# Reciprocals of the softmax sums spread over the partitions by two DMAs through DRAM

### What is the reference?

```python
scores = jnp.einsum('bsgqd,btgd->bgqst', q, k) * scale          # causal mask, 4 heads a group
attn = jax.nn.softmax(scores, axis=-1)
out = jnp.einsum('bgqst,btgd->bsgqd', attn, v).reshape(b, s, NH * D)
x = _layernorm(x + jnp.einsum('bse,he->bsh', out, weight_proj))
# scan: state = state * exp(dt * A) + (dt * u) * B_t;  y = sum over the states of state * C_t
x = _layernorm(x + (y + D * u) * silu(x))
x = _layernorm(x + relu(x @ W_up.T) @ W_down.T + sum(rw) * (x @ W_expert))
```

### What does the change do?

TensorE no longer transposes the reciprocals and ScalarE no longer copies them. Instead SyncE stores the 128 x 8 reciprocals to a row of DRAM (1,024 elements of 4 bytes, each at its own place) and loads that row to all 128 partitions. The reciprocal itself moves up in VectorE's order, from behind the first normalisation to right behind the first product with C. The loads for B and C are issued one at a time, between the store and the load of the new row and behind them. The kernel's order is otherwise the same.

```diff
+    rz_rows = nc.dram_tensor("rz_rows", (NG, QPG * S), F32, kind="Internal").ap()
...
-            def load_rows(k):
+            def load_b(k):
                 if k >= 2:
                     sp.wait_ge(drive_done, 2 * (k - 2) + 2)
                 sp.dma_start(b_row[:, k % 2, :], quad(0, k)).then_inc(b_loaded[k % 2], 16)
+
+            def load_c(k):
                 if k >= 2:
                     sp.wait_ge(hc_done, 2 * (k - 2) + 2)
                 sp.dma_start(c_row[:, k % 2, :], quad(1, k)).then_inc(c_loaded[k % 2], 16)
+
+            def store_rz(i):
+                sp.wait_ge(rsum_done, i + 1)
+                with nc.allow_non_contiguous_dma(reason="eight columns of sums to one row"):
+                    sp.dma_start(rz_rows[i].rearrange("(k p) -> p k", p=P), rsum[:, i % 2, :]).then_inc(rz_stored, 16)
+
+            def load_rz(i):
+                sp.wait_ge(rz_stored, 16 * (i + 1))
+                if i >= 2:
+                    sp.wait_ge(o_done, 2 * (i - 1))
+                sp.dma_start(rz_sb[:, i % 2, :],
+                             rz_rows[i:i + 1, :].broadcast_to((P, QPG * S))).then_inc(rz_loaded[i % 2], 16)
...
-            load_rows(0)
-            load_rows(1)
+            for k in range(2):
+                load_b(k)
+                load_c(k)
+            store_rz(0)
+            load_rz(0)
...
-            for k in range(2, QUADS):
-                load_rows(k)
-                if k == 12:
+            for s in range(1, NG):
+                store_rz(s)
+                if s + 1 < QUADS:
+                    load_b(s + 1)
+                load_rz(s)
+                if s + 1 < QUADS:
+                    load_c(s + 1)
+                if s == 11:
                     store(0)
...
             def scores_bottom(i, pair):
-                if i and pair == 0:
-                    pe.wait_ge(rz_out, i)
...
-            def inverse_sums(i):
-                pe.wait_ge(rsum_done, i + 1)
-                for k in range(2 * QPG):
-                    m = pe.transpose(rz_ps[:, k * P:(k + 1) * P], rsum[:, i % 2, k:k + 1].broadcast_to((P, P)), ident[:])
-                m.then_inc(rz_ready, 1)
...
-                if i < NG:
-                    inverse_sums(i)
...
-            def rz_copy(i):
-                act.wait_ge(rz_ready, i + 1)
-                if i >= 2:
-                    act.wait_ge(o_done, 2 * (i - 1))
-                act.activation(rz_sb[:, i % 2, :], rz_ps, ACT.Copy).then_inc(rz_out, 1)
...
-                if i < NG:
-                    rz_copy(i)
...
             def normalise_out(i, pair):
                 dve.wait_ge(pv_done, QPG * i + 2 * pair + 2)
-                dve.wait_ge(rz_out, i + 1)
+                dve.wait_ge(rz_loaded[i % 2], 16 * (i // 2) + 16)
...
                     times_c(t0)
+                if i < NG:
+                    invert_sums(i)
                 phases(tail_at(DVE_TAIL, s, "a"))
...
                     normalise_out(j, 0)
-                if i < NG:
-                    invert_sums(i)
```

More of the change, by code:

```diff
@@ L166, in decoder_kernel @@
         s_bot = [s_ps[:, 1 + n, :].rearrange("p (h t) -> p h t", h=2) for n in range(2)]
-        rz_ps = s_ps[:, 1:3, :].rearrange("p c n -> p (c n)")
         in_ps = [pt_ps, t_ps, o_ps, proj_ps]
@@ L193, in decoder_kernel @@
         scores_ready, max_done, exp_done = sem("scores_ready"), sem("max_done"), sem("exp_done")
-        rsum_done, rz_ready, rz_out = sem("rsum_done"), sem("rz_ready"), sem("rz_out")
+        rsum_done, rz_stored = sem("rsum_done"), sem("rz_stored")
+        rz_loaded = [sem(f"rz_loaded{n}") for n in range(2)]
         pt_ready, pt_out, pv_done, o_done = sem("pt_ready"), sem("pt_out"), sem("pv_done"), sem("o_done")
```

### What did one profiled run look like?

The page is one execution under the profiler, slowest core; times in us unless marked ns, Lnnn a source line. Parts: engine busy times, 40 slices in busy tenths (PEclk is TensorE's granted clock), DMA queues, the critical chain, the costliest instruction groups (busy, mean ns, idle before and its releaser), DMA issues.

```text
span 351.8 us, 5528 instructions
## 1 busy us (share of the span) xinstructions
PE 305.3 (87%) x1992; PEld 259.0 (74%) x1992; DVE 267.8 (76%) x332; ACT 221.9 (63%) x586; POOL 68.9 (20%) x99
## 2 busy tenths in 40 slices
PE   4796499998999869999999899999998998991681
PEld 2263389887898758999898799999887987770550
DVE  1959697869689978986849999868499999867012
ACT  2477397796475776686757886866578878214101
POOL 1535101000000240210002512100034121104001
PEclk9899899999899989999999999999999999997556
DMA  7997026473634351837460618375515293350000
GB/s 208 380 344 234 8 89 168 67 188 60 176 54 126 81 167 21 196 67 199 66 176 3 175 26 217 69 202 101 140 44 138 37 229 64 76 103 30 3 0 30
DMA packets 17435, 41.86 MB, mean 119 GB/s; under 512 B 3192, under 2 KB 8576, under 8 KB 17408
## 3 DMA queue, kind: packets, MB, share of 16 engines
q0 software_dynamic: 4032, 14.68, 23.5%
q1 hardware_dynamic: 13376, 26.82, 23.3%
HBM read 25.64 MB, written 1.18 MB: 76 GB/s over the span
## 4 chain that ended last, share of the span: by engine, by line
PE 45%; DVE 11%; POOL 4%; issue 4%; ACT 3%; ACTq 0%; DVEq 0%; POOLq 0%
PE proj_ps L393 9%; PE o_ps L373 5%; PE s_ps L349 4%; PE pt_ps L361 3%; PE s_ps L337 3%; PE t_ps L459 3%; PE w_ps L295 3%; PE w_ps L294 3%; PE w_ps L293 3%; PE t_ps L441 3%; DVE wqkv_f L807 3%; PE o_ps L374 2%; PE s_ps L380 2%; DVE stats L834 2%; POOL shift L1034 1%
## 5 line engine op out<-in xcount | busy, mean ns | idle before, releaser
L807 DVE TENSOR_TENSOR_SCAN wqkv_f<-wqkv_f 128x1024 f32<-128x1024 f32 x32 | 72.4, 2262 | 0.1
L393 PE MATMUL proj_ps<-wp_f,o_sb 128*128 128x256 f32 x256 | 61.3, 383 | 1.2 <-DVE o_sb L787 1.2
L1024 POOL DMA_DIRECT2D y_sb<-wqkv_f x28 | 24.5, 876 | 183.0 <-DVE wqkv_f L816 160.4
L607 ACT ACTIVATE wqkv_f<-dt,a_mat 128x255 f32<-128x255 f32 x128 | 54.2, 502 | 9.6 <-DVE dt L938 6.3
L393 PEld LDWEIGHTS proj_ps<-wp_f,o_sb 128*128 128x128 f32 x256 | 46.7, 193 | 6.9 <-DVE o_sb L787 1.7
L293 PE MATMUL w_ps<-xT_hi,wqkv_hi 128*128 128x256 f16 x154 | 42.0, 273 | 2.9 <-ACT q_sb L555 2.9
L787 DVE TENSOR_TENSOR o_sb<-o_ps,rz_sb 128x512 f32<-128x512 f32 x32 | 22.0, 688 | 28.2 <-PE o_ps L374 27.9
L373 PE MATMUL o_ps<-pt_sb,kv_sb 128*128 128x256 f32 x128 | 39.3, 389 | 4.8 <-ACT pt_sb L586 4.8
L776 DVE TENSOR_REDUCE negmax<-s_ps 128x2 f32<-128x512 f32 (+1 forms) x48 | 31.7, 684 | 13.7 <-PE s_ps L337 12.8
L294 PE MATMUL w_ps<-xT_lo,wqkv_hi 128*128 128x256 f16 x154 | 42.0, 273 | 0.0
L295 PE MATMUL w_ps<-xT_hi,wqkv_lo 128*128 128x256 f16 x154 | 42.0, 273 | 0.0
(11 more groups left out here) (143 smaller groups left out, 565.1 us busy)
## 6 DMA issues: line engine op xcount, KB each, us to landing
y_sb<-wqkv_f POOLq DMA_DIRECT2D x28, 512.0 KB, 6.1
b_row<-bc_rows SPq DMA_DIRECT2D x16, 512.0 KB, 5.8
c_row<-bc_rows SPq DMA_DIRECT2D x16, 512.0 KB, 4.3
wp_f<-in_wpT SPq DMA_DIRECT2D x1, 2048.0 KB, 14.7
wqkv_f<-in_wqkvT SPq DMA_DIRECT2D x2, 768.0 KB, 6.3
wqkv_f<-in_wqkvT SPq DMA_DIRECT2D x1, 1536.0 KB, 8.9
resid<-in_x SPq DMA_DIRECT2D x1, 1024.0 KB, 7.7
out_y<-res SPq DMA_DIRECT2D x4, 256.0 KB, 3.3
```

Of the source, the lines that this page charges most:

```text
L393: m = pe.matmul(proj_ps[:, a * HID:(a + 1) * HID], o_sb[:, h, a * P:(a + 1) * P], wp_f[:, g * QPG + h, :], start=g == h == a == 0, stop=g ...
L607: e = act.activation(decay[:, t % 2, at + 1:at + S], dt[:, j, b * S + 1:(b + 1) * S], ACT.Exp, scale=a_mat[:, j, 2 * m + n:2 * m + n + 1])
L807: dve.tensor_tensor_scan(h_st[:, t % 2, :], decay[:, t % 2, :], drive[:, t % 2, :], 0.0, ALU.mult, ALU.add).then_inc(scan_done, 1)
```

### How fast was the old version?

| | before |
|---|---|
| time, median of 3 runs | 353.17 us (351.1 to 354.35) |
| the profiled execution: its time, its span | 353.59 us, 351.8 us |
| TensorE busy | 305.3 us, 87% of the span |
| VectorE busy | 267.8 us, 76% |
| ScalarE busy | 221.9 us, 63% |
| mean granted clock of TensorE | 0.941 of full speed; 1.00 between 150 and 300 us |
| packets of SyncE's DMA queue | 13,376, 26.82 MB, 23.3% of 16 DMA engines |
| packets of GpSimd's DMA queue | 4,032, 14.68 MB, 23.5% |
| the 128 transposes of the reciprocals (L380) | 18.2 us busy, TensorE idle 8.9 us before them for the reciprocals (L780); 2% of the chain |
| ScalarE's copy of them (L592) | 1.02 us each, 16 of them |

### Faster or slower?

Slower: a run takes 4.0% more time than it did.

| | before | after |
|---|---|---|
| median | 352.13 us (4 runs, 350.11 to 354.35) | 371.91 us (4 runs, 365.05 to 376.35) |
| ratio after to before | | 1.0405, 95% interval 1.0268 to 1.0541: slower |
| the profiled execution: time, span | 353.59 us, 351.8 us | 365.05 us, 363.2 us |
| TensorE busy | 305.3 us | 292.1 us |
| ScalarE busy | 221.9 us | 208.0 us |

The ratio leaves out two of the four executions after, 376.0 and 376.35 us, which ran at a lower granted clock (0.909 and 0.911).

A forecast was written before the change was run, and what follows sets the result against it. TensorE was taken to set the pace mid-kernel, with the chain of waits through its steps. 353.2 less 7 (transposes) less 3 (waits for reciprocals) plus 1 (early reciprocal) gave 344 us, range 338 to 356.

The forecast's parts named there:

- What TensorE and ScalarE save: Mid-kernel: eight transposes (0.87 us a step) leave TensorE's order, ScalarE's 1.02 us copy too; 13.9 us at most, 7 taken.
- 7 us of it on the chain: TensorE's transposes on the chain of waits: the chain's 2% for that line is 5 to 9 us, 7 taken.
- 3 us for its waits: TensorE's waits for the reciprocals, 8.9 us in all, 3.9 in the steady part, go too; 3 us counted.
- What the early reciprocal costs: VectorE's reciprocal, moved ahead by a product, may wait some tenths for the last exponential: 1 us in all.
- That the new row is in time: Store and load of the spread reciprocals, 13 to 14 us together, fit in 18.7 us before the multiply, 5 to spare.
- the price of a packet: New store's 1,024 packets of 4 bytes: 70 ns each from the queue's mean packet, adding 4.5 us an engine.
- the transfers have slack against the added traffic in most steps: Other DMA transfers beside the new store and load: slack in most steps, with no term in the sum.
- The rival named: Store and load take 23 us, multiply 4 us late in fifteen steps, 373 us; slower by over 1% had 0.15.

### Why was the prediction wrong?

The prediction was 344 us (338 to 356), faster by about 9 us; the kernel became slower, 371.9 us against 352.1 (ratio 1.0405, 1.0268 to 1.0541).

**The cause.** The store of the reciprocals to DRAM is 1,024 writes of 4 bytes. It holds up the other transfers on the same 16 DMA engines: in the six us behind one store they moved 42 GB/s, against 184 in a stretch of the kernel before. The serial row of transfers that add the scan's products into y_sb runs through these engines. An add that left within 2 us of a store (seven did) let the next one leave only 11.1 to 13.4 us later; before, it was 6.6 us wherever the next one had to wait. Two adds fall into most steps: before, 2 x 6.1 = 12.2 us in a step of 15 to 19; after, the pair that began at 285.81 us took 20.2 us until the next could begin at 305.97, and that pair 17.8 us, until 323.76. So the row of adds became as long as the step or longer, and the chain went over from TensorE to it. With the same bytes stored in 128 packets of 32 the kernel took 347.6 us; with the tiny packets kept and the adds left out, 345.5 us; with only the store added to the kernel before, 373.0 us. The first two of these show that it takes both, tiny packets and the adds; the third that it takes nothing else of the change. That it is the adds' waiting for each other, and not their traffic, is read from the waits (21 of 28 adds waited for the one before, 4 before the change); no run took the one away without the other.

**What TensorE and ScalarE save: the mechanism was right.** The prediction took 0.87 us a step from TensorE, with 7 us of it on the chain, and 3 us for its waits. TensorE's busy time fell by 13.2 us. Where the spreading is not in the way the kernel gains 1.5% (32-byte packets) to 2.0% (no adds, which may owe some of it to their absence), 5 to 7 us of the 9 forecast. The rest comes back as waits: in the kernel with 32-byte packets TensorE's idle time is 343.2 - 292.2 = 51.0 us against 351.8 - 305.3 = 46.5 before, though the 8.9 us for the reciprocals are gone. Among others it now waits 8.1 us for ScalarE's copies of the transposed exponentials where it waited 4.8.

**What the early reciprocal costs: 1 us was allowed, and none was found.** With 32-byte packets the kernel took 347.6 us with the early and 346.8 us with the late reciprocal. The 13.3 us for which VectorE waits before it after the change are gone once the packets are larger.

**That the new row is in time: right.** The prediction gave store and load 13 to 14 us out of 18.7, 8.2 of it to the store. Measured were 7.6 to 11.5 us from the store to its load, 10.2 at the median, and 3.6 to 7.3 us for the load, and VectorE waits once, 2.2 us. So the price of a packet was too low: without the adds the load follows the store by 8.75 us or more, and a store of 128 packets lands in 1.4 us. The difference, 7.35 us over 64 - 8 = 56 packets an engine, is an estimate of 0.13 us a packet, where 70 ns were taken from the queue's mean; the last store of that kernel, with nothing beside it, took 10.36 us, which makes it 0.16 us.

**The step that failed: "the transfers have slack against the added traffic in most steps".** The prediction left the effect of the store on the other transfers out of its sum, and that sentence had no row behind it. The store's tiny packets were priced as a delay of its own row, 4.5 us, and not as time taken from all that shares the engines. The runs showed 20.8 us for the store alone, added to the kernel before, and adds on that kernel's chain of waits with 35% of the span. These should have been read: two a step at 6.1 us, each waiting for the last, and the first of them issued right behind the same product with C next to which the change puts the reciprocal. At 285.65 the store leaves and at 285.81 the add; seven of the sixteen stores leave within 2 us of an add, and most of the others while one is under way. The bytes of the store, 4 KB, gave no hint of it.

**The rival named was not the one that came.** It was that the spread row comes late, 373 us. The number is near the median, but the mechanism is another one: the row was in time. It does come late when the reciprocal is put back to its old place beside the tiny packets; that kernel took 377.3 us, and store and load of the row stand on its chain of waits with 27% of the span.

The Trainium skill, in "DMA: Bandwidth & Descriptors", Rules for kernel authors, says that a strided or non-contiguous last dimension is lowered to one descriptor per element. The trace agrees: with 32 bytes side by side SyncE's queue had 17,984 packets, with each 4 bytes at a place of their own 32,320, which is 14,336 or 16 x (1,024 - 128) more. The Trainium skill, in "DMA: Bandwidth & Descriptors", Specifications, says that below 512 bytes a transfer does a read-modify-write. No run here shows one, and size below 512 alone does not bring the hold-up: 128 packets of 32 bytes landed in 1.4 us and left the adds at 6.5 us, while beside 1,024 of 4 bytes an add took twice that.

What stays open: whether the number of the packets or their 4 bytes, side by side in DRAM, makes the hold-up, since the kernel with larger packets changed both; whether an add suffers as a link of a row or by its traffic; and why the kernel without any spreading ran at the lower granted clock (0.923 to 0.933) in eight of ten executions.

### What carries over to other kernels?

Price a scattered transfer by its packets, not its bytes, and charge it to every transfer that shares the engines: here 4 KB in 1,024 writes cost 20.8 us over sixteen steps of a kernel that didn't even read the result. Before work is moved from a compute engine to DMA, look for a row of transfers that wait for each other, and compare its sum in a step with the step's length. Write small results so that each partition's numbers lie together in DRAM, and let the reader take the odd order; whether that would work here, where the row's order matters to the multiply, was not tried.

### What did the runs show of the hardware?

The record of a 4-byte packet doesn't show what it costs. 700 of them start within 2 us, with 15.5% of the engines' time, and then for six us the engines are on record as busy with large packets of other transfers and move 42 GB/s, where they moved 184 in a stretch of the kernel before. In the kernel before no packet of an add took over 1 us; after, 158 of 3,584 did, the longest 4.3 us. A transfer can be held up behind its last packet too: one add landed some 5 us after it, where it was 0.3 to 0.5 us before. And a store of 4 KB delayed a transfer on another queue, issued by another engine, from SBUF to SBUF, which touches no DRAM at all: 6.1 us became 11.9.
